# Four routed blocks placed sooner in the chunk loop, and the normalisation chain of three of them on VectorE

### What does this kernel compute?

```
def layer(x, adj):                       # x 4096x128, adj 4096x4096
    h2 = tanh(layernorm(x) @ W_proj + b_proj)
    x = x + relu(new_adj @ (h2 @ W_gcn) + b_gcn)
    z = layernorm(x)
    scores = z @ Wg.T + bg               # 8 experts, the best 2 of each row
    p = softmax(top2(scores))
    for e in range(8):
        y = relu(z @ W1[e].T + b1[e]) @ W2[e].T + b2[e]
        x = x + combine[:, e] * y
    return x
```

### Which lines change?

`START` is changed for the last four blocks to be routed: 49, 55, 60, 67 become 46, 52, 59, 66. As `ORDER` is 1, 2, 3, 4, 0, 5, 6, 7, these are blocks 0, 5, 6 and 7. Since `END` is `START[-1] + 14`, the loop of every engine has one slot less. With `LATE = 3` VectorE runs `norm_scale` inside `add_features` for blocks 5, 6 and 7, and GpSimd for the five before; until now VectorE ran it for block 7 alone.

```
-    START = [19, 27, 35, 43, 49, 55, 60, 67]
+    START = [19, 27, 35, 43, 46, 52, 59, 66]

     AT_ADD, AT_NORM, AT_TURN, AT_COPY, AT_GATE = 2, 4, 4, 6, 6
     AT_CHOOSE, AT_SECOND, AT_EXP, AT_PLACE, AT_PROB, AT_ASSIGN = 8, 9, 9, 9, 11, 11
     OUT = 3
+    LATE = 3
...
             split_weights()
             for i, b in enumerate(ORDER):
-                if i < NB - 1:
+                if i < NB - LATE:
                     scale(i, b, routed)
                 if i:
                     scatter(i - 1, routed)
...
                 for i, b in enumerate(ORDER):
                     if n == START[i] + AT_ADD:
-                        add_features(i, b, routed, scale=(i == NB - 1))
+                        add_features(i, b, routed, scale=(i >= NB - LATE))
                     if n == START[i] + AT_NORM:
                         normalise(i, b, routed)
```

### What does the profiler show before the change?

One profiled execution on the slowest core, in us unless ns is written; L12 is line 12 of the kernel. 1 busy time (PEld: TensorE's weight loads), 2 busy tenths in 40 slices (PEclk: granted clock), 3 DMA queues, 4 the chain that ended last, 5 costly groups with the idle time before them and its releaser, 6 DMA issues. The chain is left out here.

```text
span 572.2 us, 10058 instructions
## 1 busy us (share of the span) xinstructions
PE 429.9 (75%) x2836; PEld 263.9 (46%) x2837; DVE 401.8 (70%) x991; ACT 359.3 (63%) x472; POOL 264.4 (46%) x414
## 2 busy tenths in 40 slices
PE   0347699999898999999999732039998889888700
PEld 0226344444343446445454322027776767767600
DVE  4999898758899996578795564317676667666525
ACT  1126999999979877899999110016665556655400
POOL 8666560002205628257584865504454554555510
PEclk9969899999899999999999955559999999999955
DMA  8722879785665977678583111232222222222059
GB/s 238 288 73 73 300 298 352 277 292 207 233 253 194 283 266 252 196 284 317 207 310 133 38 33 42 79 95 55 67 72 54 66 61 62 68 60 71 1 171 269
DMA packets 43111, 95.66 MB, mean 167 GB/s; under 512 B 5540, under 2 KB 31288, under 8 KB 34368
## 3 DMA queue, kind: packets, MB, share of 16 engines
q1 hardware_dynamic: 32592, 80.20, 41.3%
q0 software_dynamic: 5344, 12.70, 6.7%
q10 hardware_dynamic: 5136, 2.30, 1.4%
HBM read 83.42 MB, written 12.80 MB: 168 GB/s over the span
## 5 line engine op out<-in xcount | busy, mean ns | idle before, releaser
L1168 PE MATMUL bank<-tbuf,g_sb 128*128 128x512 f32 x512 | 235.6, 607 | 5.2 <-ACT g_sb L938 5.2
L1168 PEld LDWEIGHTS bank<-tbuf,g_sb 128*128 128x128 f32 x512 | 93.4, 192 | 99.6 <-issue 94.2
L555 POOL DMA_INDIRECT expert_rows<-abuf x80 | 83.1, 1039 | 94.7 <-ACT abuf L1034 74.1
L914 ACT ACTIVATE tbuf<-abuf 128x2048 f32<-128x2048 f32 x64 | 121.5, 1900 | 0.6 <-PE bank L1172 0.6
L918 ACT ACTIVATE tbuf<-tbuf 128x2048 f32<-128x2048 f32 x64 | 121.4, 1899 | 0.0
L528 POOL DMA_INDIRECT routed_rows<-aug,slots x64 | 79.4, 1241 | 38.2 <-DVE base L731 19.4
L747 DVE TENSOR_SCALAR ind<-abuf 128x2048 bf16<-128x2048 int32 x64 | 84.0, 1312 | 9.4 <-PE bank L1172 9.0
L1027 ACT ACTIVATE tbuf<-bank,b_sb 128x256 f32<-128x256 f32 x160 | 65.1, 487 | 29.5 <-remote 17.2
L879 DVE CAST tbuf<-tbuf 128x512 f16<-128x512 f32 x80 | 35.6, 445 | 38.2 <-ACT tbuf L1027 35.9
L338 POOL TENSOR_TENSOR mean<-stats 128x4 f32<-128x4 f32 x7 | 6.4, 913 | 112.6 <-DVE stats L677 112.5
L881 DVE TENSOR_TENSOR tbuf<-tbuf 128x512 f16<-128x512 f32 x80 | 56.4, 705 | 2.8
(11 more groups left out here) (208 smaller groups left out, 630.7 us busy)
## 6 DMA issues: line engine op xcount, KB each, us to landing
abuf<-in_adj_tiles SPq DMA_DIRECT2D x64, 1024.0 KB, 4.9
abuf<-routed_rows SPq DMA_DIRECT2D x42, 130.0 KB, 1.9
wstage<-in_w POOLq DMA_DIRECT2D x4, 1024.0 KB, 5.6
tbuf<-expert_rows SPq DMA_DIRECT2D x16, 256.0 KB, 5.4
out<-xres ACTq DMA_DIRECT2D x8, 256.0 KB, 5.1
expert_rows<-abuf POOLq DMA_INDIRECT x80
routed_rows<-pad SPq DMA_DIRECT2D x9, 130.0 KB, 7.7
routed_rows<-aug,slots POOLq DMA_INDIRECT x64
```

The source lines that it names most:

```text
L555: pool.indirect_dma_start(ys, bass.IndirectOffsetOnAxis(ap=xld[:, u, s, D:D + 1].bitcast(i32), axis=0), ysb[:, u, s, :], None, bounds_chec ...
L914: act.activation(tbuf[:, n % NBUF, :, :], abuf[:, n % NBUF, :, :], ACT.Square).then_inc(s_sq, 1)
L1168: pe.matmul(ps_feat[ib % 2][:, :], g_sb[:, c, :], tbuf[:, buf, cc, :], start=(c == 0), stop=(c == C - 1))
```

### What were the times without the change?

| | |
|---|---|
| median of 3 runs | 573.78 us (572.08 to 575.14) |
| the profiled execution, its own time | 573.92 us |
| its span in the profile | 572.2 us |
| TensorE busy (PE) | 429.9 us, 75% |
| VectorE busy (DVE) | 401.8 us, 70% |
| ScalarE busy (ACT) | 359.3 us, 63% |
| GpSimd busy (POOL) | 264.4 us, 46% |

### Did it help?

Slower: a run takes 0.66% more time than it did.

The change made the kernel slower: 577.94 us (574.69 to 586.51, 20 runs) against 573.95 us (571.09 to 577.14, 20 runs), a ratio of 1.0066 (95% interval 1.0048 to 1.0083), +4.0 us. The run of 586.51 us was in a slower state that some executions show, and the ratio leaves it out. The profiled execution has a span of 576.8 us against 572.2. The kernel's lines stand one lower, so that line 747 is now 748.

| start or end in the span, us | before | after | later by |
|---|---|---|---|
| chunk 50's counting begins | 272.16 | 272.33 | 0.2 |
| chunk 63's counting begins | 324.35 | 337.45 | 13.1 |
| block 6 is turned | 331.99 | 337.55 | 5.6 |
| block 7 is turned | 347.82 | 351.43 | 3.6 |
| first expert tile begins | 380.54 | 384.58 | 4.0 |

What follows compares the result with a forecast made beforehand. The prediction took TensorE, fully busy in the chunk loop, to bound the kernel there. Its terms, 5.3 + 5.3 + 3 - 7 = +6.6 us, gave a forecast of 580.4 us, slower, with a range of 574.5 to 587 us.

Steps and rivals of the forecast that it cites:

- the tail: Behind the loop: block 6 turned right behind the last chunk, its chain run by VectorE during the loop; about -7 us.
- TensorE was the limit in the loop: Chunk loop: TensorE is busy for all 12.00 us between 268 and 280 us, so whatever makes it wait lengthens the kernel.
- The first pause: Block 0, behind chunk 50: GpSimd scales it after the third block's scatter, ready at 277.7 against 272.4 us; +5.3 us.
- The second pause: Slot 52: TensorE's gate waits for VectorE's assign of slot 54, 13.7 us of work against TensorE's 8.4; +5.3 us.
- The smaller terms: Loop: two chains on a late VectorE, a scatter wait and a possibly lower clock; about +3 us together by estimate.
- two chains on a late VectorE: Loop: two chains of about 4 us more on a late VectorE; part of the +3 us.
- the wait for a scatter: Loop: the sixth block waits for a scatter; part of the +3 us, no size of its own.
- a lower clock: In the pauses: the granted clock may fall, as it does behind the loop; part of the +3 us.
- the +6.6 of the sum: Whole kernel: 5.3 + 5.3 + 3 - 7 = +6.6 us, slower.

### Why was the prediction right: two pauses in the loop outweigh the tail?

**The main cause.** The fifth routed block (block 0) was put three chunk slots behind the fourth instead of six, and its steps wait for the fourth's and the third's. TensorE, which was busy for all of 268 to 292 us before, was busy for 14.96 of these 24 us after, and the last chunk's counting began 13.1 us later, at 337.45 instead of 324.35 us. Changing that one number, 49 to 46, in the kernel before gave 576.91 us, ratio 1.0060 (1.0033 to 1.0087); the whole change gave 577.94 us, ratio 1.0066 (1.0048 to 1.0083). With the four slots of before and the three chains on VectorE the kernel took 570.08 us, ratio 0.9925 (0.9897 to 0.9953): the chains by themselves are a gain, and the loss comes from the slots.

**TensorE was the limit in the loop.** The prediction took from its full busy time that any pause there lengthens the kernel. That held: waits of 3.53, 5.51 and 1.52 us and 2.5 us of extra time at the lower clock make 13.1 us; 0.8 us of waiting in the loop before is gone, 0.4 us is a step that used to stand behind the last chunk, and the sum, 12.7, stands against the 12.9 us lost between chunks 50 and 63.

**The first pause** was forecast as 5.3 us, from GpSimd's program order: it scatters the third block before it scales block 0. The order held, as the chain began 0.02 us behind the scatter, but the pause was 3.53 us. The estimate let the scatter end at 270.7 us as before; it ended at 268.98. VectorE now ran the addition and statistics of block 0 at 259.73 us, where a mask had stood, and the scatter's second, third and fourth issues took 1.17, 0.96 and 1.55 us instead of 2.02 us each; that the one comes from the other is argued from their times. The prediction missed a second condition: the buffer that block 0 is normalised into is free only when the third block's scatter has landed. With block 0's chain on VectorE too, the pause was still 1.26 us, released by that landing.

**The second pause** was forecast as 5.3 us, four masks and 4.4 us of choosing and assigning on VectorE against two chunks on TensorE, and measured 5.51 us. VectorE took 13.7 us from the end of block 0's normalising to the end of the assign (275.96 to 289.66), and TensorE 8.2 us from turning block 0 to the wait (276.10 to 284.30). In four kernels with block 0 at slot 46 (the change, its slots alone, only this number, and four chains on VectorE) the gate began 14.87 or 14.88 us after VectorE began to normalise block 0, while TensorE's wait was 5.51, 3.81, 2.71 and 5.51 us. With the assign drawn ahead of two masks this wait fell to 0.99 us, but new waits of 2.78 us for a mask and 3.35 us for tanh came up, and the kernel took 580.13 us. So it is VectorE's late queue that holds TensorE; the gate is only the place where the two meet.

**The smaller terms** (two chains on a late VectorE, the wait for a scatter, a lower clock) were forecast as +3 us together. The tanh wait (1.52), the lower clock (2.5) and the 0.8 us saved make 3.2. The wait for the sixth block's buffer, which the prediction counted in, did not come with the change (VectorE normalised at once at 304.76 us), but with block 0 at slot 48 it did: both pauses at block 0 were gone and 5.51 us were lost there, 574.85 us, ratio 1.0015 (0.9989 to 1.0041).

**The tail** was forecast to give back 7 us, because VectorE would run block 6's chain during the loop. The block was turned right behind the last chunk, which is 7.5 us of the 13.1 (it came 5.6 us later than before); the rest of the tail gave 1.5 us more to the first expert tile, 0.8 of them from a gate at the full clock (1.06 instead of 1.87 us). The amount was 2 us too small, and this step of the prediction had the reason wrong for these slots: the chains weren't needed for it. With the new slots and the chains left on GpSimd block 6 waited 0.30 us and the kernel took 576.06 us, ratio 1.0037 (1.0013 to 1.0060): the loop had become so late that GpSimd was done in time. The chains on VectorE earn their time only with the old slots, where block 6 was turned at 328.11 instead of 331.99 us.

The kernel came out at +4.0 us and not at the +6.6 of the sum mostly because the tail gave back 2.1 us more. The loop cost 13.1 us where the sum had 13.6: the first pause was 1.8 us smaller, but small terms, the moved step of 0.4 us among them, made up most of that. Where VectorE's room ends is the part that stays less settled: the chains on the new slots look 1.9 us dearer than none (577.94 against 576.06 us), but the two intervals overlap.

### What carries over to other kernels?

When steps of successive blocks are interleaved at fixed slots, write down for each pair the slot of the step that produces (the assign at slot 54, the scatter that starts there and lands some 16 us later) beside that of the step that needs it (the gate at 52, the normalising at 56); a start may only be drawn forward as far as the tightest pair lets it. A shorter chain behind the loop is worth nothing as long as the drawn-forward work stalls the busy engine in the loop: time each part alone, as here one part was worth -0.75% and the other cost 0.37%. Such parts needn't add up: together they cost 0.66%.

### What did the runs show of the hardware?

GpSimd's scatter issues took up to 2.02 us each beside VectorE's masks, and about 0.96 us each (0.95 to 1.06) when VectorE stood still or ran small float32 operations. In the kernel before, timeline of GpSimd:

```profile
258.85 2.02 POOL L528 DMA_INDIRECT routed_rows<-aug,slots  x1 [0.30 <-issue]
261.17 2.02 POOL L528 DMA_INDIRECT routed_rows<-aug,slots  x1 [0.30 <-issue]
263.49 2.02 POOL L528 DMA_INDIRECT routed_rows<-aug,slots  x1 [0.30 <-issue]
...
267.25 0.95 POOL L528 DMA_INDIRECT routed_rows<-aug,slots  x1 [0.30 <-issue]
```

The first of them ends at 260.87, 0.12 us behind the mask's first operation, which started at 259.53 and ends at 260.75. The second and third also end 0.12 us behind such an operation (263.19 and 263.07, 265.51 and 265.39). The Trainium skill says on the page "SBUF — State Buffer", section "SBUF: two separate sides", that VectorE in some modes and GpSimd share a port pair as an exclusive lock, held for a whole instruction. The durations here agree with that; no run varied the form of VectorE's operations, so it isn't shown.

A pause of 5.51 us left TensorE at the lower of its two levels (1.2 of 2.4 GHz) for a while and cost 2.5 us of extra time; the granted clock was 0.84 and 0.88 in the windows 280 to 292 and 292 to 304 us. A pause of 3.53 us was followed by a transpose of 0.66 us at the full clock in the kernel with the change, and by one of 1.12 us and a chunk of 5.98 us in the kernel before with only block 0 moved to slot 46, after 3.51 us. The Trainium skill, page "TensorE: Matmul & The Clock Gate", section "Part 1", has the throttled clock as the default that activity releases; the two cases show that pauses of the same length can cost 0 or some 2.8 us.

From the end of the last scatter issue to the release of the buffer it took 3.6 us (270.21 to 273.80) with four chains on VectorE, 4.3 us (297.77 to 302.08) with block 0 at slot 48, and 5.1 us (305.50 to 310.62) with the assign drawn forward.
